# Attention over image patches and text: position products kept in device memory, scores contracted over patch stacks

### What is the reference?

```python
patches = x.reshape(B, n, p, n, p).transpose(0, 1, 3, 2, 4).reshape(B, n * n, p * p)   # 1024 x 49
h = jnp.einsum('bnd,ed->bne', patches, W) + b + pos
h = jnp.concatenate([h, txt], axis=1)                      # (8, 1101, 256)
...
def _L0_attn_ref(src, Wq, bq, Wk, bk, Wv, bv, Wo, bo):
    q = src @ Wq.T + bq
    k = src @ Wk.T + bk
    v = src @ Wv.T + bv
    mask = ((q[:, :, 0] != 0) & (k[:, :, 0] != 0))[:, :, None]
    scores = jnp.einsum('bid,bjd->bij', q, k) * scale
    prob = jax.nn.softmax(jnp.where(mask, scores, -1e9), axis=-1)
    prob = jnp.where(mask, prob, 0.0)
    return jnp.einsum('bij,bjd->bid', prob, v) @ Wo.T + bo
...
h = h + _L0_attn_ref(_layernorm(h, axis=-1), ...)
h = h + _L0_ffn_ref(_layernorm(h, axis=-1), ...)           # top 2 of 8 experts, by batch
```

### Which lines change?

An image token before normalisation is a patch product plus a position row that is the same in every batch. The change splits the score accordingly.

- Set-up: the products position x position, position x text, text x position and text x text, for all batches, are made once and written to a 1640 x 1640 fp32 tensor `pp` in device memory, in 26 pieces through three staging tiles.
- Text: the text rows of all batches are normalised and folded, and their values made, in set-up; a batch's part is read back by DMA.
- Scores: what involves patches is one contraction over 114 rows (two stacks of 49 and a few statistics), so a score tile takes 9 matmuls instead of 18. The normalised tokens, their transposes and the 256-deep query products go; two short products, `keys` and `queries`, and a spread of 1/std (`spread_rstd`) come in.
- Each row tile: 128 x 1101 values of `pp` are read into one of three buffers, GpSimd multiplies 1024 columns by the keys' 1/std, and VectorE's one instruction adds the scores, scales and takes the minimum of the negated row in place of the maximum. The exponential works in that buffer, and the transposes read it.
- GpSimd's scaling of the layer's second norm, for the token sum, goes to ScalarE.

```diff
+        pp = nc.dram_tensor("pp", (NIMG + NTX, NIMG + NTX), F32, kind="Internal").ap()
...
+            def write_piece(n):
+                sp.wait_ge(pp_a, n + 1)
+                sp.wait_ge(pp_d, dve_pieces(n))
+                if n < 2 * NIT:
+                    row, r = (n % NIT) * P, P
+                    lo, w = (0, NIMG) if n < NIT else (NIMG, NTX)
+                else:
+                    k = (n - 2 * NIT) // 2
+                    row, r = NIMG + k * P, tx_rows(k)
+                    lo, w = (0, NIMG) if n % 2 == 0 else tx_span(k)
+                    if n % 2:
+                        w = min(w, NTX - lo)
+                        lo += NIMG
+                sp.dma_start(pp[row:row + r, lo:lo + w], stage_at(n, w, r)).then_inc(st_out[n % 3], 16)
...
+            def load_pairs(t):
+                b, i = t // NT, t % NT
+                r = LASTR if i == NT - 1 else P
+                row = NIMG + b * NTXT if i == NT - 1 else i * P
+                if t >= 3:
+                    sp.wait_ge(t_ready, NC * (t - 2))
+                sp.dma_start(buf[0:r, t % 3, 0:NIMG], pp[row:row + r, 0:NIMG]).then_inc(ld_pp[t % 3], 16)
+                at = NIMG + b * NTXT
+                sp.dma_start(buf[0:r, t % 3, NIMG:S], pp[row:row + r, at:at + NTXT]).then_inc(ld_pp[t % 3], 16)
...
+            def static_k(b, c):
+                m = b * NC + c
+                w = images(c) * P
+                if m:
+                    pool.wait_ge(k_lo, m)
+                pool.wait_ge(r_done, m + 1)
+                pool.wait_ge(crs_done, m + 1)
+                at = slice(c * CW, c * CW + w)
+                pool.tensor_tensor(Kf[RB:KR, 0:w], stat[RB:KR, at], r_at(b)[RB:KR, at], ALU.mult).then_inc(k_stat, 1)
+                pool.wait_ge(k_stat, m + 1)
+
+            def scaled_pairs(t):
+                b, i = t // NT, t % NT
+                r = LASTR if i == NT - 1 else P
+                pool.wait_ge(ld_pp[t % 3], 32 * (t // 3 + 1))
+                if i == 0:
+                    pool.wait_ge(r_done, NC * (b + 1))
+                x = buf[0:r, t % 3, 0:NIMG]
+                pool.tensor_tensor(x, x, r_at(b)[0:r], ALU.mult).then_inc(ppr_done, 1)
...
             def body(b, c, has_next):
+                t = b * NT + c * TC
+                more = t + TC < NB * NT
+                scaled_pairs(t + 2)
+                if t:
+                    token_sum(t - 2)
                 if has_next:
                     ln1(b + 1, c)
+                    static_k(b + 1, c)
+                if more:
+                    scaled_pairs(t + 3)
+                if t:
+                    token_sum(t - 1)
+                ln2(b, c, 0)
+                if has_next:
                     add_bo(b + 1, c)
-                ln2_sum(b, c, 0)
-                ln2_sum(b, c, 1)
-                ln2_sum(b, c, 2)
+                if more:
+                    scaled_pairs(t + 4)
+                ln2(b, c, 1)
+                token_sum(t)
...
+            def copy_rstd(b, c, bank):
+                w = images(c) * P
+                act.wait_ge(r_ready, b * NC + c + 1)
+                act.activation(r_at(b)[:, c * CW:c * CW + w], ps[:, bank, 0:w], ACT.Copy).then_inc(r_done, 1)
...
             def exp_tile(b, c, j):
+                t = b * NT + c * TC + j
                 r = nrows(c, j)
-                act.wait_ge(shift_done, b * NT + c * TC + j + 1)
-                act.activation(probs[0:r, 0:S].rearrange("p (a b) -> p a b", b=SW), scores[0:r], ACT.Exp,
-                               bias=smax[0:r, j, 2:3], scale=SCALE, accum_out=smax[0:r, j, 3:4]).then_inc(exp_done, 1)
...
+                act.wait_ge(max_done, t + 1)
+                act.activation(buf[0:r, t % 3, 0:S], buf[0:r, t % 3, 0:S], ACT.Exp,
+                               bias=smax[0:r, j, 0:1], scale=-1.0, accum_out=smax[0:r, j, 1:2]).then_inc(exp_done, 1)
...
+            def shift(b, c, j):
+
...
                 dve.wait_ge(s_ready, t + 1)
-                dve.reduce_max(smax[0:r, j, 0:1], scores[0:r], AX_XY).then_inc(max_done, 1)
-                dve.wait_ge(max_done, t + 1)
-                dve.tensor_tensor(smax[0:r, j, 1:2], smax[0:r, j, 0:1], cr, ALU.add).then_inc(full_max, 1)
-                dve.wait_ge(full_max, t + 1)
-                dve.tensor_scalar(smax[0:r, j, 2:3], cr, smax[0:r, j, 1:2], SCALE, ALU.subtract, ALU.mult
-                                  ).then_inc(shift_done, 1)
+                dve.wait_ge(ppr_done, t + 1)
+                if t >= TC:
+                    dve.wait_ge(o_done, t - TC + 1)
+                rows = buf[0:r, t % 3, 0:S].rearrange("p (a b) -> p a b", b=SW)
+                dve.tensor_tensor_reduce(rows, scores[0:r], rows, crs[0:r, at:at + 1], 3.0e38, ALU.add, ALU.min,
+                                         smax[0:r, j, 0:1]).then_inc(max_done, 1)
 
...
             def three(dst, lhs, rhs):
 
-                n = 0
-                for h in range(DH):
+                n, last = 0, 3 * len(lhs[0]) - 1
+                for h in range(len(lhs[0])):
                     for a, r in ((0, 0), (0, 1), (1, 0)):
-                        m = pe.matmul(dst, lhs[a][h], rhs[r][h], start=(n == 0), stop=(n == 3 * DH - 1))
+                        m = pe.matmul(dst, lhs[a][h], rhs[r][h], start=(n == 0), stop=(n == last))
                         n += 1
                 return m
...
+            def embed(b, T, bank):
+                c, j = T // TC, T % TC
+                pe.wait_ge(staged, b * NC + c + 1)
+                p = pst[:, j * P:(j + 1) * P]
+                pe.matmul(ps[:, bank, 0:D], p, wt_hi[:], start=True, stop=False)
+                pe.matmul(ps[:, bank, 0:D], p, wt_lo[:], start=False, stop=True).then_inc(h_ready, 1)
+
+            def spread_rstd(b, c, bank):
+
+                pe.wait_ge(rs1_done, b * NC + c + 1)
+                for j in range(images(c)):
+                    T = c * TC + j
+                    m = pe.matmul(ps[:, bank, j * P:(j + 1) * P], rs1[:, T:T + 1].to_broadcast([P, P]), ident[:],
+                                  start=True, stop=True)
+                m.then_inc(r_ready, 1)
+
+            def keys(b, c, bank):
+                w = images(c) * P
+                pe.matmul(ps[0:RB, bank, 0:w], selk_hi[:], pst[:, 0:w], start=True, stop=False)
+                pe.matmul(ps[0:RB, bank, 0:w], selk_lo[:], pst[:, 0:w], start=False, stop=True).then_inc(k_ready, 1)
+
+            def queries(b, c, bank):
+                n = images(c)
+                pe.wait_ge(sg_done, b * NC + c + 1)
+                pe.matmul(ps[0:KR, bank, 0:n * P], selq_hi[:], pst[:, 0:n * P], start=True, stop=False)
+                pe.matmul(ps[0:KR, bank, 0:n * P], selq_lo[:], pst[:, 0:n * P], start=False, stop=False)
+                for j in range(n):
+                    m = pe.matmul(ps[0:KR, bank, j * P:(j + 1) * P], sgt[:, j].rearrange("p a k -> p (a k)")[:, 0:KR],
+                                  ident[:], start=False, stop=(j == n - 1))
+                m.then_inc(q_ready, 1)
 
...
-            def queries(b, c, hds=(0, 1)):
-
-                w = width(c) + width(c) % 2
-                pe.wait_ge(xt_lo, b * NT + (c + 1) * TC)
-                for hd in hds:
-                    bank = (GB if b or c else GB0)[hd]
-                    three(ps[:, bank, 0:w], [[A[:, h, hd * P:(hd + 1) * P] for h in range(DH)] for A in (A_hi, A_lo)],
-                          [[xT_at(X, b, h, c * CW, w) for h in range(DH)] for X in (xT_hi, xT_lo)]).then_inc(g_ready, 1)
+                p = pst[:, j * P:(j + 1) * P]
+                pe.matmul(ps[:, bank, 0:VW], p, wvs_hi[:], start=True, stop=False)
+                pe.matmul(ps[:, bank, 0:VW], p, wvs_lo[:], start=False, stop=True).then_inc(v_ready, 1)
 
             def scores_of(b, c, j):
                 r = nrows(c, j)
-                pe.wait_ge(g_lo, DH * (b * NC + c + 1))
+                m = b * NC + c
+                pe.wait_ge(q_lo, m + 1)
                 if c == 0 and j == 0:
-                    pe.wait_ge(xt_lo, NT * (b + 1))
+                    pe.wait_ge(k_lo, NC * (b + 1))
+                    pe.wait_ge(kq_in, 16 * 4 * (b + 1))
+                    pe.wait_ge(k_pad, min(b, 1) + 1)
                 s = slice(j * P, j * P + r)
                 for n in range(3):
-
-                    m = three(ps[0:r, n, 0:SW + 1], [[G[:, h, s] for h in range(DH)] for G in (G_hi, G_lo)],
-                              [[xT_at(X, b, h, n * SW, SW + 1) for h in range(DH)] for X in (xT_hi, xT_lo)])
-                m.then_inc(s_ready, 1)
+                    i = three(ps[0:r, n, 0:SW + 1], [[Q[:, lo, m % 4, s]] for lo in range(2)],
+                              [[k_at(lo, b, n * SW, SW + 1)] for lo in range(2)])
+                i.then_inc(s_ready, 1)
...
+            def fold_g(g, X, lo, w, banks):
+
+                for hd in range(DH):
+                    three(ps[:, banks[hd], 0:w], [[A[:, h, hd * P:(hd + 1) * P] for h in range(DH)] for A in (A_hi, A_lo)],
```

(377 more changed lines are left out.)

1498 lines of the change are left out of this document (842 added, 656 removed).

### What did one profiled run look like?

How to read it: one execution, slowest core, us unless ns; L and a number is a source line. 1 busy time by engine, 2 the same in 40 slices (tenths; PEclk the granted TensorE clock), 3 DMA queues, 4 the chain that set the end, 5 groups by cost and what they waited for, 6 DMA issues and landing times.

```text
span 1114.2 us, 21765 instructions
## 1 busy us (share of the span) xinstructions
PE 1088.0 (98%) x7906; PEld 1069.7 (96%) x7906; DVE 915.0 (82%) x2280; ACT 557.0 (50%) x1158; POOL 478.9 (43%) x810
## 2 busy tenths in 40 slices
PE   7899999999999999999999998999999999999998
PEld 6799999999999999999999997999999999999997
DVE  4798888888888888888888554888889888888885
ACT  3544444444444434334443335767676676766752
POOL 4744334334434344333334223844445445453541
PEclk9999999999999999999999998999999999999999
DMA  6000000000000000000000003303032130303000
GB/s 170 1 1 1 1 1 1 1 1 1 1 2 1 1 1 1 1 1 1 1 1 1 1 1 95 101 18 110 26 102 78 50 112 27 101 29 103 24 28 27
DMA packets 39436, 34.28 MB, mean 31 GB/s; under 512 B 12499, under 2 KB 35235, under 8 KB 39331
## 3 DMA queue, kind: packets, MB, share of 16 engines
q1 hardware_dynamic: 37971, 32.38, 9.5%
q10 hardware_dynamic: 1360, 0.53, 0.2%
HBM read 23.88 MB, written 9.02 MB: 30 GB/s over the span
## 4 chain that ended last, share of the span: by engine, by line
PE 88%; DVE 5%; POOL 2%; issue 1%; DMA 1%; ACT 0%; SPq 0%; DVEq 0%; POOLq 0%
PE ps L1400 39%; PE ps L1478 20%; PE ps L1747 18%; PE ps L1352 9%; DVE h_lo L1231 1%; PE ps L1423 1%; DMA w_raw<-in_L_ffn_W 1%; PE ps L1406 1%; PE ps L1407 1%; PE ps L1424 1%; POOL w_hi L676 1%; DVE smax L1062 0%; POOL Z_r L627 0%; DVE w_lo L1208 0%; POOL Z_r L631 0%
## 5 line engine op out<-in xcount | busy, mean ns | idle before, releaser
L1478 PE MATMUL ps<-V_hi,PT_hi 128*128 128x256 f32 (+3 forms) x648 | 183.6, 283 | 1.1 <-DVE PT_lo L1157 1.1
L1478 PE MATMUL ps<-V_hi,PT_lo 128*128 128x256 f32 (+3 forms) x648 | 182.8, 282 | 0.0
L1478 PE MATMUL ps<-V_lo,PT_hi 128*128 128x256 f32 (+3 forms) x648 | 182.7, 282 | 0.0
L1747 PE MATMUL ps<-w_hi,h_hi 128*128 128x256 f32 (+1 forms) x576 | 166.2, 289 | 1.9 <-DVE h_lo L1231 1.6
L757 ACT ACTIVATE probs<-ps,smax 128x1101 f32<-128x1101 f32 (+1 forms) x72 | 84.9, 1180 | 161.5 <-DVE smax L1066 161.5
L1747 PE MATMUL ps<-w_hi,h_lo 128*128 128x256 f32 (+1 forms) x576 | 161.6, 281 | 0.0
L1747 PE MATMUL ps<-w_lo,h_hi 128*128 128x256 f32 (+1 forms) x576 | 161.2, 280 | 0.0
L906 ACT ACTIVATE gel<-ps,b_sb 128x384 f32<-128x384 f32 (+1 forms) x192 | 106.2, 553 | 103.6 <-PE ps L1400 83.1
L1400 PE MATMUL ps<-xT_hi,G_hi 128*128 128x368 f32 (+1 forms) x432 | 148.8, 344 | 0.0
L1231 DVE TENSOR_TENSOR h_lo<-gel,h_hi 128x384 fp32r<-128x384 f32 (+1 forms) x192 | 122.1, 679 | 26.6 <-ACT h_hi L909 26.5
L1400 PE MATMUL ps<-xT_lo,G_hi 128*128 128x368 f32 (+1 forms) x432 | 142.8, 331 | 0.0
(11 more groups left out here) (224 smaller groups left out, 2888.8 us busy)
## 6 DMA issues: line engine op xcount, KB each, us to landing
w_raw<-in_L_ffn_W SPq DMA_DIRECT2D x31, 512.0 KB, 5.2
out<-yb SPq DMA_DIRECT2D x64, 128.0 KB, 1.7
b_raw<-in_L_ffn_b SPq DMA_DIRECT2D x16, 128.0 KB, 6.0
img<-in_x SPq DMA_DIRECT2D x2, 784.0 KB, 8.5
posb<-in_L_tok_pos SPq DMA_DIRECT2D x2, 512.0 KB, 11.6
Z<-in_txt SPq DMA_DIRECT2D x1, 616.0 KB
out<-yb SPq DMA_DIRECT2D x8, 77.0 KB
w_raw<-in_L_ffn_W SPq DMA_DIRECT2D x2, 256.0 KB, 2.8
```

What stands on the lines that cost most here:

```text
L1478: m = pe.matmul(ps[0:r, OB, 0:D], PT[0:kr, kt, 0:r], v_at(V, b, kt, kr), start=(n == 0), stop=(n == 3 * NT - 1))
L1747: ins = pe.matmul(y_psum(j, r), H[:, slot(c, f), j * P:j * P + r], w2_at(W, b, k)[:, q * D:(q + 1) * D], start=(i == 0), stop=(i == 3 * NF ...
```

### How fast was the old version?

| | |
|---|---|
| time, median of 3 runs | 1115.57 us (1114.05 to 1117.44) |
| profiled execution: its own time, its span | 1116.12 us, 1114.2 us |
| busy over the span: PE, VectorE, ScalarE, GpSimd | 98%, 82%, 50%, 43% |
| busy from 210 to 280 us (of 70): PE, VectorE, ScalarE, GpSimd | 70.00, 60.83, 30.11, 26.97 us |
| chain that ended last: PE, VectorE | 88%, 5% |
| device memory, from 210 to 280 us | 1 GB/s |
| device memory, 0 to 20 us | 222 GB/s |

### What was predicted before the run?

Attention was taken as bound by TensorE, at 8.8 us a tile. Set-up 80 us longer and attention 111 shorter sum to -31, to 1084 us; 1080 was put because set-up may hide waits, range 1042 to 1122.

### Did it help?

Slower: a run takes 10.9% more time than it did.

The changed kernel takes 1237.82 us (median of 4 runs, 1234.54 to 1240.57) against 1115.76 us: a ratio of 1.1093, 95% interval 1.1054 to 1.1132. It is 122 us slower, where 1080 us, some 36 less, was forecast, within 1042 to 1122.

The account below looks back on a forecast made before the run.

Parts of the forecast that it names:

- 511 for the other: Attention, first to last exponential: 71 tiles at 7.2 us each, 111 us less than before.
- the price of GpSimd's new product: Attention: a 128x1024 product, 2.37 us each time, brings GpSimd to about 6.0 us of a tile, with waits between.
- Attention bound by TensorE, 1.5 us a tile off by nine score products: Attention: TensorE busy without a gap while VectorE and GpSimd have room; nine score products fewer give 1.5 us a tile.
- GpSimd gets 2.37 us a tile and the engines wait for each other, 7.2 us a tile: Attention: TensorE 6.9, GpSimd about 6.0, VectorE under 6.5 us; engines so close wait for each other, so 7.2 a tile.
- The forecast's own case against itself: Attention: VectorE's traffic slows GpSimd's scaling, in-order waits hold tiles at 8.1 us; about 1148 us; chance of slower 0.15.
- Set-up 80 us longer: Before the first exponential: 63 us of large products plus 15 of smaller products and staging waits; start near 128, not 47.7.
- 6.9 was forecast: Attention: the TensorE work a tile would need, some 6.9 us, after products removed and short ones added.

### Why was the prediction wrong?

The kernel is 122 us slower because set-up grew by 111 us (the first exponential starts at 158.8 us instead of 47.7) and attention, which was to pay for it, gave nothing back: first to last exponential took 630.1 us against 622.5. The forecast had 80 us for the one and 511 for the other, so 119 of its 158 us of error lie in attention and 31 in set-up. The step that cost most is the price of GpSimd's new product: that it would hold VectorE was put at nothing, and it held VectorE's product of mask and reciprocal row sum, one column, for 86 us in all. Moving that one instruction to ScalarE took 75 us off attention.

1. *Attention bound by TensorE, 1.5 us a tile off by nine score products.* The products did halve. In the chain of the change, nine take 1.53 us:

```profile
414.54 1.53 PE ps L1842 x9
```

But the step from there to the time failed. TensorE was without a gap before only as long as its products were the longest work; in the kernel before with half the score products and nothing else changed, a tile went from 8.77 to 8.26 us and the kernel from 1115.7 to 1079.6 us, a third of the 108 us taken away. VectorE was then busy 63 of 70 us, TensorE 64.

2. *GpSimd gets 2.37 us a tile and the engines wait for each other, 7.2 us a tile.* The length was right (2.26 us), its effect was mispriced. It was counted as GpSimd's own time. That costs little: with that product cut to one column and the same waits, a tile takes 7.72 us, and with the whole product, but the mask product on ScalarE, 7.81. What it did was to hold a VectorE instruction of 0.15 us, with both inputs in SBUF, until GpSimd was through, 1.9 us in the median, with the next tile's minimum behind it. With GpSimd's product cut to one column the instruction was back at 0.15 us. Moving that one instruction to ScalarE made the kernel 77 us faster (1237.8 to 1160.7). The forecast's own case against itself named the mechanism roughly (GpSimd slowed by VectorE) but in the wrong direction: VectorE was slowed, GpSimd's product was no longer than forecast, and a tile took 8.87 us, not 8.1.

   The Trainium skill, "SBUF — State Buffer", section "SBUF: two separate sides", has the rule: VectorE and GpSimd share a port pair by an exclusive lock, and a VectorE instruction with two SBUF inputs that comes second to a GpSimd instruction which reads SBUF is blocked until that one ends. The trace agrees: 408.72 + 1.94 us ends with GpSimd's 408.65 + 2.00. VectorE's long instruction with one input in PSUM was not held. It adds scores and position products and takes the minimum; with the mask product on ScalarE it ran for over 1 us beside GpSimd's product in 66 of 72 tiles, and took 1345/1356/1367 ns (min/median/max).

```profile
L1471 DVE CUSTOM_DVE_ANT_0 buf<-ps,buf,crs x72: 1345/1356/1367, 158.3 to 713.1; 128x1101 f32<-128x1101 f32 x64, 77x1101 f32<-77x1101 f32 x8
```

3. *Set-up 80 us longer.* It was 111. The products themselves were about as priced: TensorE is busy 79 of the 80 us from 20 to 100. What the sum left out is for the most part behind them: it took the preparation of the first batch as it was. From its first embedding product to its first scores that took 23.5 us before (the first two rows) and 44.3 after, 21 us more:

```profile
17.21 0.36 PE L1406 MATMUL ps<-wt_hi,Z_r 98*128 98x256 f32 x1
...
40.71 0.34 PE L1400 MATMUL ps<-xT_hi,G_hi 128*128 128x368 f32 x1
...
109.96 0.55 PE ps L1853
...
154.24 3.11 PE ps L1842 x9
```

   The first batch is now prepared in three rounds, one for each chunk, each through all engines (patches staged, embedding, statistics, 1/std spread, keys, queries, values) and each waiting for the last. The chain of waits has the stagings of patches at these times:

```profile
109.30 0.53 ACT pst L953
...
123.84 0.51 ACT pst L953
...
138.11 0.32 ACT pst L953
```

   So some 14.4 us a round, and the first scores start at 154.2, 47 us behind the last text values (107.0). TensorE was busy 30 of the 60 us from 100 to 160. In the last round the same hold strikes, 7.25 us:

```profile
146.97 4.63 POOL L813 TENSOR_TENSOR buf<-buf,R 128x1024 f32<-128x1024 f32 x2
...
151.60 1.99 POOL L813 TENSOR_TENSOR buf<-buf,R 128x1024 f32<-128x1024 f32 x1
...
146.62 7.25 DVE L1411 SCALAR_TENSOR_TENSOR K<-Kf,kb,K 114x256 fp32r<-114x256 f32 x1 [0.57 <-ACT K L964]
```

   It went, to 0.67 us, when GpSimd's products were cut to one column. Leaving out five of the six matmuls of every position and text product gave only 22 us of set-up: copies then waited for the writes to device memory (7.7 us the longest), and the three rounds took 46.8 us from the first staging to the first scores, where they had taken 44.9.

4. *What a repaired attention would be worth.* With the mask product on ScalarE attention is 68 us shorter than before (554.8 against 622.5), the kernel still 45 us slower. So the hold alone does not decide the sign. Nor does the length of set-up beyond the forecast: 80 us more against these 68 would still be about 12 us slower, an estimate from these two numbers. Of the 0.6 us a tile between 7.8 and the 7.2 assumed, 0.2 is TensorE's own work (busy 417.9 of the 460 us from 200 to 660 us, 7.1 a tile at a granted clock of 0.97, where 6.9 was forecast). It is idle 0.7 us a tile, most of it in a wait for VectorE's low part of the turned probabilities: 27.0 us in 58 tiles, so about 0.47 a tile.

```profile
PE ps L1882 <- DVE PT_lo L1649: 27.0, 19, 1.9
```

   Whether another order of VectorE's work would take this wait away was not tried. Nor was a set-up that prepares the three chunks of the first batch side by side.

### What carries over to other kernels?

Before giving GpSimd a long elementwise product over SBUF, list VectorE's instructions with two SBUF inputs and move the short ones off VectorE, or give them an input in PSUM (not tried here): a 0.15 us instruction held for 2 us in front of the critical one cost 1.06 us a tile, while the 2.3 us of GpSimd's own time cost next to nothing. That an engine is 100% busy does not tell how soon the next engine sets the pace; halve its work in the old kernel first, at one run, and see how much shows. Price set-up that is done once by its chain through the engines, not by the sum of its products.

### What did the runs show of the hardware?

VectorE's two-input instruction did not get in between GpSimd's products: it began at 146.62 us beside the last of three sums of 128x256 on GpSimd (two SBUF inputs, to 147.01) and stood to 153.87, over two products back to back and a third behind a short fill. TensorE's granted clock was 1.00 from 20 to 100 us, where it was busy 79 of 80 us, and 0.77 and 0.63 in the two stretches of 30 us behind, with 18.64 and 11.32 us of work: a mean of its two levels of 2.4 and 1.2 GHz. The timeline shows the lower level behind a gap of 6 us, in products of 512 columns of the same kind (start, duration):

```profile
99.52 0.40 PE L1842 MATMUL ps<-XP_hi,G_hi 128*128 128x512 f32 x1
99.76 0.40 PE L1842 MATMUL ps<-XP_lo,G_hi 128*128 128x512 f32 x1
...
111.38 0.63 PE L1842 MATMUL ps<-XP_hi,G_hi 128*128 128x512 f32 x1
111.81 0.63 PE L1842 MATMUL ps<-XP_lo,G_hi 128*128 128x512 f32 x1
...
114.48 0.39 PE L1842 MATMUL ps<-XP_hi,G_lo 128*128 128x512 f32 x1
114.72 0.39 PE L1842 MATMUL ps<-XP_hi,G_hi 128*128 128x512 f32 x1
```

They follow one another every 0.24, then 0.43, then 0.24 us, so the preparation of the first batch ran in part at the lower clock. The first nine score products, at 154.24 us, took 3.11 us at a granted clock of 0.50 (154 to 158 us), where nine took 1.53 at 414.54 at 1.00 (414 to 416.2).
